# A fused graph, FFN and attention kernel: other engines and orders at the FFN's entry, the attention's entry and the output

### What is the reference?

```python
sim  = einsum("bhnd,bhmd->bnm", Q(ctx), K(ctx)) / (sqrt(32) * 4)
A    = sigmoid(sim) * (sim >= top_k(sim, 153)[..., -1:])
g    = sigmoid(gamma_raw)
x    = x + (1 - g) * layernorm(x) + g * (A + A.T) * 0.5

h    = act_quant(layernorm(x))                       # 8 bits, scale per row
inner= silu(h @ ternary(w_gate).T) * (h @ ternary(w_up).T)
x    = x + act_quant(fwht(inner)) @ ternary(w_down).T

q    = layernorm(x)                                  # 32 query heads, 8 key heads of 16
x    = x + softmax(q @ ctx.T / 4) @ ctx              # per head

x    = x + bf16(fp8(layernorm(x)) @ fp8(weight).T * scales)
```

### What was edited?

- FFN entry: ScalarE copies four turned blocks of the up weight that VectorE copied, and all eight of the down weight. VectorE adds the graph sums of tiles 4 to 7 after the first quantised tile. For tiles 8 to 15 TensorE adds x to the sum in PSUM through the identity, and ScalarE copies the result over x. In steps 0 and 1 gate and up alternate between two banks each. The down weight's turns move to step 2, its column sums to step 3.
- Attention entry: the transposes of tile 14's normalised rows are issued four row products earlier in unit 1; the normalising of tile 15 comes after the fourth exponential.
- End: the x rows of three batches are stored during the attention. The last unit's sum is added by VectorE. The last three tiles are added by VectorE in SBUF and stored once, the last one in two halves.

The diff, cut to its core:

```diff
+def store_rows(sp, m, i):
+    sp.dma_start(m["out"][i // TB, (i % TB) * P:(i % TB + 1) * P, :], m["X"][:, i, :]).then_inc(m["x_out"], 16)
...
-        return k < NW or k >= 2 * NW and k % 2 == 1
+        return k < NW + 4 or k >= 2 * NW
...
-        return HA if t == 0 else HB if t == 1 else H0[:, t % 2, :, :]
+        return HA if t in (0, 2) else HB if t == 1 else H0[:, t % 2, :, :]
+    def zt(t):
+        return Z0 if t == 0 else ZT
...
-        return ps[:, 4 + (k % 4 if k < 2 * NW else (k - 2 * NW) % 3), :]
+        return ps[:, 4 + k % (4 if k < 2 * NW else 2), :]
...
+    def gate_bank(i, c):
+        return TA if i < 2 and c % 2 else Gp
+    def up_bank(i, c):
+        return TBk if i < 2 and c % 2 else Up
+    def bank_turns(i, c):
+        return 4 * i + c - (1 if i < 2 else 0)
...
+                if head and g >= TB and b:
+                    sp.wait_ge(add_ok, KV * b)
+                    store_rows(sp, m, (b - 1) * TB + g - TB)
...
+            evacuate(1, range(4))
             act.wait_ge(ab, 1)
-            magnitudes(2, (0,))
             deviations(0)
-            magnitudes(2, (1, 2, 3))
+            magnitudes(2, (0, 1))
+            def rows_copied(few):
+                for i in few:
+                    act.wait_ge(atp, i + 1)
+                    act.activation(m["X"][:, i, :], sum_bank(i), ACT.Copy).then_inc(xcp, 1)
             def between(i, c):
+                rows_copied({(0, 2): (8,), (0, 3): (9,), (1, 0): (10,), (1, 1): (11,), (1, 2): (12,), (1, 3): (13, 14, 15)}.get((i, c), ()))
                 if (i, c) == (0, 0):
+                    magnitudes(2, (2, 3))
+                elif (i, c) == (0, 1):
                     deviations(1)
+                elif (i, c) == (0, 2):
                     act.wait_ge(ws_ok, 3)
-                elif (i, c) == (0, 1):
-                    weight_rounded(2, (0, 1))
-                elif (i, c) == (0, 2):
+                    weight_rounded(2, (0,))
+                elif (i, c) == (0, 3):
+                    weight_rounded(2, (1,))
+                elif (i, c) == (1, 0):
                     weight_rounded(2, (2, 3))
-                elif (i, c) == (0, 3):
+                elif (i, c) == (1, 1):
                     weight_signs((0, 1))
-                elif (i, c) == (1, 0):
+                elif (i, c) == (1, 2):
                     weight_signs((2, 3))
-                elif (i, c) == (1, 1):
+                elif (i, c) == (1, 3):
                     deviations(2)
-                elif i == 1:
-                    evacuate(2, (2 * c - 3,))
-                    if c == 3:
-                        evacuate(2, (5, 7))
-                elif (i, c) == (2, 1):
-                    deviations(3)
+                elif i == 2:
+                    if c == 2:
+                        deviations(3)
+                    evacuate(2, (2 * c, 2 * c + 1))
...
-            normal(NT - 1)
+            squares(NT - 1)
...
                     for n in range(16):
                         act.wait_ge(st_ps, 16 * (u - 2) + n + 1)
                         act.activation(PT[:, g % 2 * TB + n // G, n % G, :], ST[:, BANKS[n], :], ACT.Exp, scale=HD ** -0.5).then_inc(e_ok, 1)
+                        if n == 3 and u == 2:
+                            scaled_rows(NT - 1)
...
-                    if k >= 2 * NW + 3:
-                        evacuated(pe, k - 3)
+                    if k >= 2 * NW + 2:
+                        evacuated(pe, k - 2)
...
                     i = b * TB + t
-                    if i >= 4:
+                    if i >= 2 * TB + 2:
+                        pe.wait_ge(xcp, i - 2 * TB - 1)
+                    elif i >= 4:
                         pe.wait_ge(xup, i - 3 if i < 2 * TB else i - 1)
-                    pe.matmul(sum_bank(i), m["EYE"], SIM[:, i, :], start=True, stop=False, skip_group_check=True)
+                    if i >= 2 * TB:
+                        pe.matmul(sum_bank(i), m["EYE"], m["X"][:, i, :], start=True, stop=False, skip_group_check=True)
+                    pe.matmul(sum_bank(i), m["EYE"], SIM[:, i, :], start=i < 2 * TB, stop=False, skip_group_check=True)
                     for u in range(TB):
                         ins = pe.matmul(sum_bank(i)[:, u * P:(u + 1) * P], SIM[:, b * TB + u, t * P:(t + 1) * P], m["EYE"],
                                         start=False, stop=u == TB - 1, skip_group_check=True)
...
-            graph(0, (0, 1))
+            graph(0)
             turned(1, range(4))
-            graph(0, (2, 3))
+            graph(1, (0,))
             turned(1, range(4, 8))
-            graph(1)
+            graph(1, (1, 2, 3))
...
+                if (i, c) == (2, 0):
+                    pe.wait_ge(in_ok, 2 * TB)
...
+                if i == 3:
+                    evacuated(pe, 3 * NW - 1)
...
-                        if 4 * i + c >= 1:
-                            pe.wait_ge(sg_ok, 4 * i + c)
+                        if bank_turns(i, c) >= 1:
+                            pe.wait_ge(sg_ok, bank_turns(i, c))
...
-                            ins = pe.matmul(Gp, XQT[:, i % 2, k, :], m["WGT"][:, k, c * 512:(c + 1) * 512], start=k == 0, stop=k == KT - 1)
+                            ins = pe.matmul(gate_bank(i, c), XQT[:, i % 2, k, :], m["WGT"][:, k, c * 512:(c + 1) * 512], start=k == 0, stop=k == KT - 1)
...
-                        if 4 * i + c >= 1:
-                            pe.wait_ge(in_ok, 4 * i + c)
+                        if bank_turns(i, c) >= 1:
+                            pe.wait_ge(in_ok, bank_turns(i, c))
...
-                            ins = pe.matmul(Up, XQT[:, i % 2, k, :], m["WUT"][:, k, c * 512:(c + 1) * 512], start=k == 0, stop=k == KT - 1)
+                            ins = pe.matmul(up_bank(i, c), XQT[:, i % 2, k, :], m["WUT"][:, k, c * 512:(c + 1) * 512], start=k == 0, stop=k == KT - 1)
...
                         elif c == 0:
-                            pe.wait_ge(xup, NT)
+                            pe.wait_ge(xcp, 2 * TB)
                         for q in range(4):
-                            ins = pe.matmul(Y[:, c % 2, q * P:(q + 1) * P], ZT[:, c % 2, q, :], m["HAD"], start=True, stop=True)
+                            ins = pe.matmul(Y[:, c % 2, q * P:(q + 1) * P], zt(i - 2)[:, c % 2, q, :], m["HAD"], start=True, stop=True)
...
-                    if i < 2:
-                        graph(2 + i, (c,))
-                    if i == 1 and c >= 2:
-                        turned(2, ((0, 1, 2), (3, 4))[c - 2])
-                if i == 1:
-                    turned(2, (5, 6, 7))
-                if i == 2:
-                    evacuated(pe, 3 * NW - 2)
-                    evacuated(pe, 3 * NW - 1)
-                    for q in range(IT):
-                        ins = pe.matmul(Dn, ONESB, m["WDT"][:, q, :], start=q == 0, stop=q == IT - 1)
-                    ins.then_inc(cs_ps, 1)
+                    if (i, c) == (0, 1):
+                        total(2)
+                    for t in {(0, 1): (8,), (0, 2): (9,), (0, 3): (10,), (1, 0): (11,), (1, 1): (12,), (1, 2): (13,), (1, 3): (14, 15)}.get((i, c), ()):
+                        graph(t // TB, (t % TB,))
+                    if i == 2:
+                        turned(2, (2 * c, 2 * c + 1))
+                    if (i, c) == (3, 1):
+                        evacuated(pe, 3 * NW - 2)
+                        for q in range(IT):
+                            ins = pe.matmul(Dn, ONESB, m["WDT"][:, q, :], start=q == 0, stop=q == IT - 1)
+                        ins.then_inc(cs_ps, 1)
...
                     product(NT - 1, range(4 * (c - 1), 4 * c))
-                elif c == 6:
-                    normal_turned(NT - 2)
+                    if c == 2:
+                        normal_turned(NT - 2)
...
                     parts(NT - 1)
-                if quot:
...
-                if i == 0:
-                    if c == 0:
-                        weight_scale(2)
-                    else:
-                        add_rows((2 * TB + c - 1,))
-                    if c == 2:
-                        deviation(1)
-                elif i == 1:
-                    add_rows((2 * TB + 3 + c,))
-                    if c == 0:
-                        row_stats(2)
-                    if c == 2:
-                        deviation(2)
-                        evacuate(2, (0,))
-                    if c == 3:
-                        evacuate(2, (2,))
-                        add_rows((NT - 1,))
-                        evacuate(2, (4, 6))
-                elif c == 0:
+                if (i, c) == (0, 2):
+                    weight_scale(2)
+                    deviation(1)
+                elif (i, c) == (1, 2):
+                    v.wait_ge(xcp, TB)
+                    row_stats(2)
+                elif (i, c) == (2, 0):
+                    deviation(2)
+                elif (i, c) == (2, 1):
+                    v.wait_ge(xcp, 2 * TB)
                     row_stats(3)
-                elif c == 2:
+                elif (i, c) == (2, 3):
```

(88 more changed lines are left out.)

1 line of the change is left out of this document (removed).

### What did one profiled run look like?

The page is one execution under the profiler, slowest core; times in us unless marked ns, Lnnn a source line. Parts: engine busy times, 40 slices in busy tenths (PEclk is TensorE's granted clock), DMA queues, the critical chain, the costliest instruction groups (busy, mean ns, idle before and its releaser), DMA issues. The chain is left out here.

```text
span 941.0 us, 14033 instructions
## 1 busy us (share of the span) xinstructions
PE 789.6 (84%) x4731; PEld 382.1 (41%) x4731; DVE 804.9 (86%) x1233; ACT 693.2 (74%) x1165; POOL 321.6 (34%) x514
## 2 busy tenths in 40 slices
PE   7303378879999999998878999999999999999754
PEld 3102254545666666666522333333333333322222
DVE  4899985999999999999675888898888888999785
ACT  3889968456878878877637777777787777777775
POOL 6153300011534334333334333333333333333324
PEclk9756588999999999999977999999999999999969
DMA  9505040000011011012931322333233222000078
GB/s 314 188 1 179 0 179 1 1 1 1 1 35 34 1 35 34 1 35 52 125 61 35 44 43 44 45 44 44 44 44 44 44 44 44 2 2 2 1 223 135
DMA packets 49527, 51.90 MB, mean 55 GB/s; under 512 B 7600, under 2 KB 38320, under 8 KB 48944
## 3 DMA queue, kind: packets, MB, share of 16 engines
q1 hardware_dynamic: 44080, 46.42, 21.4%
q0 software_dynamic: 5376, 4.59, 3.1%
HBM read 34.34 MB, written 16.25 MB: 54 GB/s over the span
## 5 line engine op out<-in xcount | busy, mean ns | idle before, releaser
L1518 DVE TENSOR_REDUCE mem<-ps 128x2 f32<-128x1024 f32 x256 | 305.7, 1222 | 57.1 <-PE ps L933 52.9
L661 ACT ACTIVATE mem<-ps 128x512 f32<-128x512 f32 x512 | 281.1, 612 | 90.5 <-PE ps L912 87.4
L912 PE MATMUL ps<-mem 99*128 99x512 bf16 x512 | 180.4, 387 | 8.6 <-ACT mem L661 4.6
L933 PE MATMUL ps<-mem 96*128 96x512 bf16 x512 | 156.2, 386 | 4.6 <-DVE mem L1518 4.3
L953 PE MATMUL ps<-mem 128*32 128x512 f32 x1024 | 136.2, 605 | 0.0
L912 PEld LDWEIGHTS ps<-mem 99*128 99x128 bf16 x512 | 48.8, 97 | 175.1 <-ACT mem L661 115.6
L1431 DVE TENSOR_TENSOR mem<-mem 128x1024 f32<-128x1024 f32 x64 | 78.0, 1219 | 0.4
L1432 DVE TENSOR_TENSOR mem<-mem 128x1024 f32<-128x1024 f32 x64 | 78.0, 1219 | 0.0
L881 PE MATMUL ps<-mem 128*128 128x128 f32 x512 | 71.2, 282 | 4.3 <-ACT mem L612 4.3
L870 PE MATMUL ps<-mem 128*128 128x512 bf16 x256 | 67.3, 386 | 4.9 <-DVE mem L1496 4.8
L865 PE MATMUL ps<-mem 128*128 128x512 bf16 x256 | 66.6, 383 | 5.7 <-ACT mem L607 5.7
(11 more groups left out here) (231 smaller groups left out, 1358.2 us busy)
## 6 DMA issues: line engine op xcount, KB each, us to landing
mem<-q_parts SPq DMA_DIRECT2D x96, 128.0 KB, 4.0
q_parts<-mem SPq DMA_DIRECT2D x24, 256.0 KB, 3.0
mem<-in_x SPq DMA_DIRECT2D x4, 1024.0 KB, 11.5
mem<-in_L_ffn_w_gate SPq DMA_DIRECT2D x4, 1024.0 KB, 14.4
mem<-in_L_ffn_w_up SPq DMA_DIRECT2D x4, 1024.0 KB, 6.7
mem<-in_L_ffn_w_down SPq DMA_DIRECT2D x4, 1024.0 KB, 6.8
out<-mem SPq DMA_DIRECT2D x16, 256.0 KB, 3.3
out<-mem POOLq DMA_DIRECT2D x16, 256.0 KB, 3.9
```

The lines of the kernel that those rows point to most:

```text
L661: act.activation(PT[:, g % 2 * TB + n // G, n % G, :], ST[:, BANKS[n], :], ACT.Exp, scale=HD ** -0.5).then_inc(e_ok, 1)
L912: pe.matmul(ST[:, BANKS[n], :], KS[0:ROWS, d, k, t * P:(t + 1) * P], QS[0:ROWS, d, G * k + j, :], start=True, stop=True).then_inc(st_ps, 1)
L933: ins = pe.matmul(SM[half(u, c)][:, h, :], QS[0:KROWS, d, G * k + 2 * (c % 2) + h, t * P:(t + 1) * P], KS[0:KROWS, d, k, :], start=True, s ...
L1518: v.tensor_reduce(MX[:, g % 2, 2 * (c % 2):2 * (c % 2) + 2, c // 2:c // 2 + 1], SM[half(u, c)], AX.X, ALU.max, negate=True).then_inc(mx_ok, 1)
```

### What were the times without the change?

| what | value |
|---|---|
| median time | 943.83 us |
| profiled execution: time, span | 942.81 us, 941.0 us |
| PE busy | 789.6 us (84%) |
| DVE busy | 804.9 us (86%) |
| ACT busy | 693.2 us (74%) |
| POOL busy | 321.6 us (34%) |
| mean granted TensorE clock | 0.933 |

### What did the forecast say?

TensorE, busy nearly throughout the long even FFN and attention stretches, keeps its work there, so only three joints change. Gains of 4, 5 and 3 us sum to 12 us: 944 less 12 is 932 us, range 925 to 938 us.

### Faster or slower?

Run time went down by 1.1%.

The changed kernel takes 933.48 us, the median of four runs (932.03 to 934.09), against 943.85 us for the kernel before on the same chip: the ratio is 0.9890, with a 95% interval of 0.9873 to 0.9907. That is 10.4 us less. The profiled execution has a span of 931.3 us, 9.7 us less than before.

The account below looks back on a forecast made before the run.

Parts of the forecast that it names:

- 4 us at the FFN entry: FFN entry, steps 0 to 3: earlier start and shorter first two steps, less what steps 2 and 3 take back; net 4 us earlier.
- 5 us at the attention entry: Attention entry: first exponential follows the last squares about 5.5 us earlier, less under 1 us for work moved in; net 5 us.
- 3 us at the end: End of the kernel: halved product, VectorE's addition and a plain store replace GpSimd's last accumulating transfers, saving about 3 us.
- early transposes and late normalising bring the gain together: Attention entry: transposes four row products earlier and normalising behind four exponentials give the first exponential about 5.5 us earlier.
- The early stores: Attention: the early stores of x were said to lie under the attention; no size was given.
- the first step opens: FFN entry: with VectorE's four evacuations on ScalarE and four row additions behind the first tile, it starts 4.5 us earlier.
- steps 0 and 1: FFN's first two steps: 43 to 45 us, against 47 us before the change.
- what is taken back in steps 2 and 3: FFN steps 2 and 3: 3 us of the earlier gain are lost again.
- four more copies of the down weight: FFN step 2: eight evacuations at 1.02 us on ScalarE where four were before, 4.1 us more.
- The reason given for the two banks: FFN's first two steps: with two banks TensorE no longer stands behind ScalarE and VectorE; no separate size given.
- the x passes: FFN's first two steps: eight passes add 8.2 us to TensorE, while the down weight's turns leave it.
- The size of an x pass: FFN's first two steps: each x pass on TensorE takes 1.02 us, eight take 8.2 us.

### Why was the prediction right in the whole, and where a term missed?

The prediction was 932 us, from a sum of 12 us: 4 us at the FFN entry, 5 us at the attention entry, 3 us at the end. Measured were 933.48 us, 10.4 us less than before, inside the range of 925 to 938 us.

**The main cause is the attention entry, 5 us of the 10.4.** With that entry put back alone the kernel took 937.67 us, a ratio of 0.9947 to the kernel before against 0.9890 with the whole change. In the kernel before, ScalarE's first exponential stood behind the scale of tile 15, which GpSimd computed only after splitting tile 14, whose transposes TensorE made only after tile 15's product. Four row products earlier, they let GpSimd split tile 14 during that product. The prediction priced this rightly, 5 us, but named only ScalarE's wait for the transposes and its normalising, not GpSimd's queue between the two, and said that early transposes and late normalising bring the gain together. With the normalising alone put back the kernel took 932.52 us: the transposes carry most of the gain, and all that the time can show. That the late normalising adds 1 to 2 us isn't excluded, as the interval (ratio 0.9871 to 0.9914) reaches 2.3 us above the changed kernel. With the old entry GpSimd split tile 14 until 491.43 us and ended tile 15's scale only at 493.07 us; ScalarE stood 4.75 us behind it, and every exponential behind that in ScalarE's queue. The Trainium skill, "PSUM — Partial Sum Buffer", section "Engine vs sequencer instructions", says that ScalarE's, VectorE's and GpSimd's queues are strictly first in, first out; the trace agrees.

**The end was right**, 3 us said, 3.2 to 3.6 us measured: with the old end alone put back the kernel took 936.38 us, and its last stage 46.2 us where the changed one takes 42.6 us. Nearly all of it lies behind ScalarE's last copy of a product, from whose end to the end of the span it is 6.1 us in the kernel before and 3.0 us in the changed one. So it comes from VectorE's addition and a plain store in the place of an accumulating transfer: in the last stage the accumulating ones land a median of 4.0 us after their issue, the plain ones at its end 2.1 us. What the halved product does in it isn't shown apart. The early stores cost the attention nothing that the trace shows.

**The FFN entry was the term that missed**: 4 us said, about 1.4 us measured by the ratios (934.16 us with the old entry alone put back, with intervals that overlap), and 1.1 to 3.6 us at the opening of step 4 in the four traces with the new entry, by the clock that step 0 was granted. Two of its steps were right or near: the first step opens 4.8 us earlier against the work ahead of it (4.5 said), because VectorE is freed of four copies and four additions; steps 0 and 1 take 43.0 us (43 to 45 said), 39.9 us where step 0 ran at full clock. The step that failed is what is taken back in steps 2 and 3: 3 us said, 7.2 us measured (38.86 to 46.05 us; 7.2 to 8.3 us in the four traces). It counted four more copies of the down weight for ScalarE there, 4.1 us. But of the four that ScalarE made before, only the last falls in step 2, which opened at 183.28 us; the first was made at 172.91 us, and the others are

```profile
177.28 1.02 ACT L516 ACTIVATE mem<-ps 128x1024 bf16<-128x1024 bf16 x1 [2.37 <-PE ps L739]
...
181.81 1.02 ACT L516 ACTIVATE mem<-ps 128x1024 bf16<-128x1024 bf16 x1 [3.51 <-PE ps L739]
...
183.52 1.02 ACT L516 ACTIVATE mem<-ps 128x1024 bf16<-128x1024 bf16 x1 [0.68 <-PE ps L739]
```

So ScalarE got seven more copies in these steps, and with them the deviations of tiles 8 to 11 (2.55 us) that used to fall in step 1: its busy time in steps 2 and 3 rose by 9.4 us. TensorE's turns of the down weight, which moved in from step 1, had no price in the sum at all: TensorE has 7.2 us more busy time in these two steps, part of it the lower clock in step 2. And waits come on top: at the opening of step 2 TensorE waits 2.95 us for a copy which ScalarE makes only after it has copied tile 15's sum and taken those deviations.

**The reason given for the two banks failed too.** With two banks TensorE was said to stand no longer behind ScalarE and VectorE. It still does: in step 0 it waits 2.44 us for ScalarE's sum of the down weight's magnitudes. With one bank each it waits 2.65 us for VectorE's product of gate and up instead, and the kernel took 933.44 us; steps 0 and 1 took 41.95 us, where they take 39.9 to 43.0 us with two banks. So no gain of the second banks is shown; by the ratios (0.9908 and 0.9890) one of 1.7 us isn't excluded. And the x passes, whose cost the prediction took into its sum as 8.2 us of TensorE's time, are a loss: with VectorE adding those rows instead, and two banks kept, the kernel took 929.76 us, 2.2 us less than the changed kernel by the ratios, whose intervals just overlap, and 3.7 us less as measured on two chips. Counted from the last VectorE instruction ahead of the entry that all share, step 4 opens 3.7 to 5.8 us earlier in its trace than in the four with x passes, and what is gained is in steps 2 and 3 (42.6 us against 46.1 to 47.2 us). So of what TensorE is given in the FFN's first steps the banks brought nothing that shows, and the x passes cost 2 to 4 us; the entry's small net gain is its earlier start.

The size of an x pass was a little high as well. The next pass begins 0.86 us after an x pass (145.97 and 146.83 us), as a matmul's length in the rows overlaps its neighbour; four bf16 matmuls of the same width take 0.87 us there (145.10 to 145.97 us). Eight passes are then 6.9 us, not 8.2. The Trainium skill, "FP8 and Floating Point Precision", section "TensorE Precision Notes", says that true FP32 takes four passes through the array, and the rows agree with it.

### What carries over to other kernels?

Where several engines hand one tile on, look for the instruction that stands first in a queue without being due first, and follow the wait through the queues: moving one group of four transposes forward was worth 5 us, half of all that this large change brought. An earlier start of a pipelined stretch is worth only what is left where its even part begins: read the gain there, not at the step that shrank. And before an operation is put on another engine, compare what that engine has to do in these steps with their length, and look at what will stand behind it: with the x passes TensorE is busy 20.4 of the 21.1 us of step 1, and ScalarE's copy of the last sum held four tiles' deviations back into step 2, where TensorE waited for them.

### What did the runs show of the hardware?

TensorE's granted clock fell after one wait and not after an equal one. In step 0 of the changed kernel TensorE ran two chunks of gate and up, waited 2.44 us, and from 138 to 144 us had 0.50 of full speed, the 1.2 GHz level. In the kernel with only the normalising put back, whose program is the same up to there, it waited 2.44 us as well and had 1.00. The windows view of these 6 us has the clock as its third value from the end. The changed kernel:

```profile
138.00:144.00 6.00, 5.85 (x15) 3.74 (x16) 1.11 (x2) 3.13 (x5) 0.00 (x0) 0.50 0.00 1
```

The kernel with only the normalising put back:

```profile
138.00:144.00 6.00, 5.62 (x25) 3.35 (x26) 1.84 (x4) 4.53 (x9) 0.00 (x0) 1.00 0.02 4
```

Step 0 took 21.96 us in the one and 18.78 us in the other. The same was seen in the FFN's last steps: from one down product to the next there it was 16.1 us at 1.00 (before and changed), and 18.3 us, the first 16 of them at 0.79, with VectorE adding the rows. That accounts for 2.2 us of what this kernel had gained at step 4 and did not keep in its profiled execution. What decides it stays open. So a difference of some 2 us in one stretch of one trace is no finding without the clock beside it; here the 5 us of the attention entry and the 3.4 us of the end are the same in all traces to within 0.7 us and 0.3 us, and the FFN entry's 1.4 us is within what the clock alone moves.
